# Down and up weights loaded as pairs of tiles into double slots, x ahead of each chunk's last pair, stores held until the last weight load is issued

**Profiler page.** The page is one execution under the profiler, slowest core; times in us unless marked ns, Lnnn a source line. Parts: engine busy times, 40 slices in busy tenths (PEclk is TensorE's granted clock), DMA queues, the critical chain, the costliest instruction groups (busy, mean ns, idle before and its releaser), DMA issues.

```text
span 253.9 us, 1957 instructions
## 1 busy us (share of the span) xinstructions
PE 200.5 (79%) x768; PEld 56.8 (22%) x768; DVE 128.8 (51%) x194; ACT 12.2 (5%) x17; POOL 0.2 (0%) x4
## 2 busy tenths in 40 slices
PE   0576449936981995999999998977777897899993
PEld 0000011201110120444333322221221222133440
DVE  0165614642562266000222249966667866789983
ACT  0000000000000000620150040000000000000000
POOL 0000000000000000000000000000000000000000
PEclk9998757985896599799999999999999999999998
DMA  6999999999999999999999869999999999995997
GB/s 247 426 423 418 428 421 422 418 427 419 425 431 413 418 400 429 422 430 419 423 418 425 324 212 422 364 421 428 427 425 426 428 427 425 430 423 232 422 401 305
DMA packets 14265, 101.86 MB, mean 401 GB/s; under 512 B 1712, under 2 KB 1712, under 8 KB 2864
## 3 DMA queue, kind: packets, MB, share of 16 engines
q1 hardware_dynamic: 10944, 83.89, 79.9%
q10 hardware_dynamic: 3312, 17.85, 17.0%
HBM read 84.95 MB, written 16.78 MB: 401 GB/s over the span
## 4 chain that ended last, share of the span: by engine, by line
PE 49%; DMA 47%; DVE 2%; issue 0%; SPq 0%
PE main_ps L124 22%; DMA ring<-wdu 22%; DMA ring<-wdd 21%; PE gen_ps L114 15%; PE main_ps L136 11%; DMA x_sb<-x 4%; DVE turned L179 1%; DVE wu L186 1%; DVE x_sb L212 0%; SPq L86 0%
## 5 line engine op out<-in xcount | busy, mean ns | idle before, releaser
L114 PE MATMUL gen_ps<-ring,small_sb 128*32 128x512 f32 x512 | 78.7, 692 | 45.6 <-DMA ring<-wdd 26.6
L179 DVE STREAM_TRANSPOSE turned<-gen_ps 128x512 f32<-128x512 f32 x64 | 45.8, 716 | 106.0 <-PE gen_ps L114 105.9
L124 PE MATMUL main_ps<-x_sb,neck 128*128 128x512 f32 x128 | 66.1, 651 | 2.6 <-DMA x_sb<-x 2.6
L136 PE MATMUL main_ps<-neck,wu 128*128 128x512 f32 x128 | 61.3, 612 | 0.7 <-DVE wu L186 0.7
L212 DVE SCALAR_TENSOR_TENSOR x_sb<-main_ps,small_sb,x_sb 128x512 f32<-128x512 f32 x64 | 45.7, 744 | 1.8
L124 PEld LDWEIGHTS main_ps<-x_sb,neck 128*128 128x128 f32 x128 | 23.7, 201 | 47.9 <-issue 47.9
L114 PEld LDWEIGHTS gen_ps<-ring,small_sb 128*32 128x32 f32 x512 | 10.7, 114 | 103.9 <-DMA ring<-wdd 50.0
L136 PEld LDWEIGHTS main_ps<-neck,wu 128*128 128x128 f32 x128 | 22.3, 189 | 40.1 <-issue 26.8
L186 DVE SCALAR_TENSOR_TENSOR wu<-turned,base 128x256 f32<-128x256 f32 x32 | 19.1, 597 | 1.1
L186 DVE SCALAR_TENSOR_TENSOR neck<-turned,base 128x256 f32<-128x256 f32 x32 | 19.1, 596 | 1.1
L228 ACT ACTIVATE neck<-main_ps,small_sb 128x512 f32<-128x512 f32 x16 | 10.9, 687 | 34.6 <-PE main_ps L124 34.6
## 6 DMA issues: line engine op xcount, KB each, us to landing
ring<-wdd SPq DMA_DIRECT2D x32, 1024.0 KB, 9.4
ring<-wdu SPq DMA_DIRECT2D x32, 1024.0 KB, 13.5
x_sb<-x SPq DMA_DIRECT2D x8, 1536.0 KB, 12.4
out<-x_sb ACTq DMA_DIRECT2D x12, 1024.0 KB, 8.8
x_sb<-x SPq DMA_DIRECT2D x4, 1024.0 KB, 19.7
out<-x_sb ACTq DMA_DIRECT2D x7, 512.0 KB, 4.5
wu<-bases ACTq DMA_DIRECT2D x1, 1024.0 KB, 10.3
out<-x_sb ACTq DMA_DIRECT2D x2, 256.0 KB, 3.2
```

The costliest lines, as they stand in the source:

```text
L114: last = nc.tensor.matmul(gen_ps[g % GEN_BANKS][QUAD * j:QUAD * j + QUAD, :], cond_t, ring[:, g % RING, j * BANK:(j + 1) * BANK], start=Tr ...
L124: mm = nc.tensor.matmul(main_ps[b % ACC_BANKS][:, :], neck[:, b, c * NECK:(c + 1) * NECK], x_sb[:, c, b, :], start=(c == 0), stop=(c == DC ...
L136: nc.tensor.matmul(main_ps[acc_bank_of_up(u)][:, :], wu[:, c % 2, b, :], neck[:, b, :], start=True, stop=True).then_inc(up_done, 1)
L179: nc.vector.transpose(turned[:, g % GEN_BANKS, :], gen_ps[g % GEN_BANKS][:, :])\
```

**Starting point.**

| | before |
|---|---|
| time, median of 3 (lowest, highest) | 256.75 us (256.38, 256.86) |
| the profiled execution: time, span | 255.69 us, 253.9 us |
| mean granted TensorE clock | 0.923 |
| busy: PE, DVE, ACT | 200.5 us (79%), 128.8 us (51%), 12.2 us (5%) |
| moved by DMA | 101.86 MB, mean 401 GB/s over the span |
| read, written | 84.95 MB, 16.78 MB |
| the chain of waits, by kind | PE 49%, DMA 47%, DVE 2% |

**Computes.**

```python
dWd = ((cond @ Wdd.T + bdd) * 0.1).reshape(B, BN, D)     # Wdd: (BN*D, H), 33.5 MB
dWu = ((cond @ Wdu.T + bdu) * 0.1).reshape(B, D, BN)     # Wdu: (D*BN, H), 33.5 MB
down = relu(einsum('bld,bnd->bln', x, Wd + dWd) + bd)
up = einsum('bln,bdn->bld', down, Wu + dWu) + bu
return x + up
```

**Patch.** Two neighbouring weight tiles are laid out side by side in DRAM (2 MB a load, 16 KB a partition row). `ring` keeps its size in SBUF, as two double slots in place of four single ones. The down weights have four double slots: these two and two that lie in `x_sb`, in the places of batches 6 to 13 of chunks 2 and 3, which x fills later. Loads of a chunk's first-wave x go ahead of the chunk's last double in place of behind the next chunk's first tile. The up tiles are generated in pairs between the down chunks of the later waves, at other places than before, and all eight of the first chunk's are generated ahead of the last four downs. In the up phase the two `up` of a step go ahead of the step's `generate` (but in the last step of a chunk), and VectorE follows in the same order. Stores carry eight batches (16 KB rows) in chunks 1 and 2 and mostly four in chunks 0 and 3; those from chunk 1 on wait for `generated` to reach the count at which the last weight load is issued, where before those from chunk 2 on waited for the last load to land.

```diff
@@ -13,14 +13,31 @@
 TILE = NQ * BANK
 TILES = NECK * DIM // TILE
 CH_TILES = TILES // DCH
-RING = 4
+BOTH = 2 * TILE
+DOUBLES = TILES // 2
+CH_DOUBLES = DOUBLES // DCH
 WAVES = [(0, 6), (6, 12), (12, 16)]
-GROUP = 4
+GROUP = 8
 DELTA_SCALE = 0.1
+RING = 2
+DOWN_SLOTS = 4
+SPARE = slice(WAVES[1][0], WAVES[1][0] + BOTH // SEQ)
+def slot_of(d):
+    return d % DOWN_SLOTS if d < DOUBLES else (d - DOUBLES) % RING
+def loads_of_slot(d):
+    return d // DOWN_SLOTS + 1 if d < DOUBLES else DOUBLES // DOWN_SLOTS + (d - DOUBLES) // RING + 1
 
 
 def acc_bank_of_up(u):
@@ -43,7 +60,7 @@
 
         neck = sbuf("neck", [P, BATCH, DCH * NECK])
         wu = sbuf("wu", [P, 2, BATCH, P])
-        ring = sbuf("ring", [P, RING, TILE])
+        ring = sbuf("ring", [P, RING, BOTH])
         turned = sbuf("turned", [P, GEN_BANKS, BANK])
         base = sbuf("base", [P, DIM])
         small_sb = sbuf("small_sb", [P, QUAD + 1 + DCH])
@@ -53,12 +70,15 @@
 
         raw = wu[:, 1].rearrange("p b n -> p (b n)").rearrange("p (k n) -> p k n", k=4)
 
+        slots = [ring[:, n, :] for n in range(RING)]
+        slots += [x_sb[:, c, SPARE, :].rearrange("p b l -> p (b l)") for c in range(RING, DOWN_SLOTS)]
         gen_ps = [ctx.enter_context(nc.psum_tensor(f"gen_ps{n}", [P, BANK], f32)) for n in range(GEN_BANKS)]
         main_ps = [ctx.enter_context(nc.psum_tensor(f"main_ps{n}", [P, SEQ], f32)) for n in range(ACC_BANKS)]
 
         bases_loaded = sem("bases_loaded")
         small_loaded = sem("small_loaded")
-        tile_loaded = [sem(f"tile_loaded{n}") for n in range(RING)]
+        tiles_loaded = [sem(f"tiles_loaded{n}") for n in range(DOWN_SLOTS)]
         x_loaded = [[sem(f"x_loaded{w}_{c}") for c in range(DCH)] for w in range(len(WAVES))]
         base_made = sem("base_made")
         generated = sem("generated")
@@ -78,41 +98,51 @@
                 b0, b1 = WAVES[w]
                 sp.dma_start(x_sb[:, c, b0:b1, :], xw[w][c]).then_inc(x_loaded[w][c], 16)
 
-            def load_tile(g):
-
-                if g >= RING:
-                    sp.wait_ge(generated, g - RING + 1)
-                src = wdd[g] if g < TILES else wdu[g - TILES]
-                sp.dma_start(ring[:, g % RING, :], src).then_inc(tile_loaded[g % RING], 16)
+            def load_down(d):
+                if d >= DOWN_SLOTS:
+                    sp.wait_ge(generated, 2 * (d - DOWN_SLOTS) + 2)
+                sp.dma_start(slots[slot_of(d)], wdd[d]).then_inc(tiles_loaded[slot_of(d)], 16)
+            def load_up(e):
+                d = DOUBLES + e
+                before = DOUBLES - DOWN_SLOTS + e if e < RING else d - RING
+                sp.wait_ge(generated, 2 * before + 2)
+                sp.dma_start(slots[slot_of(d)], wdu[e]).then_inc(tiles_loaded[slot_of(d)], 16)
 
             for c in range(DCH):
-                for k in range(CH_TILES):
-                    load_tile(c * CH_TILES + k)
-
-                    if k == 0 and c > 0:
-                        load_x(0, c - 1)
-            load_x(0, DCH - 1)
+                for k in range(CH_DOUBLES):
+                    if k == CH_DOUBLES - 1:
+                        load_x(0, c)
+                    load_down(c * CH_DOUBLES + k)
             load_x(1, 0)
             load_x(1, 1)
-            load_tile(TILES)
+            sp.wait_ge(generated, TILES - 2)
             load_x(1, 2)
-            load_tile(TILES + 1)
+            load_up(0)
+            sp.wait_ge(generated, TILES)
             load_x(1, 3)
-            for c in range(DCH):
-                load_tile(TILES + 2 + c)
+            load_x(2, 0)
+            load_up(1)
+            for c in range(1, DCH):
                 load_x(2, c)
-            for k in range(2 + DCH, TILES):
-                load_tile(TILES + k)
+            for e in range(2, DOUBLES):
+                load_up(e)
 
         @block.tensor
         def _(pe):
             def generate(g):
-                pe.wait_ge(tile_loaded[g % RING], 16 * (g // RING + 1))
+                d = g // 2
+                if g % 2 == 0:
+                    pe.wait_ge(tiles_loaded[slot_of(d)], 16 * loads_of_slot(d))
                 if g >= GEN_BANKS:
                     pe.wait_ge(gen_turned, g - GEN_BANKS + 1)
                 for j in range(NQ):
+                    col = g % 2 * TILE + j * BANK
                     last = nc.tensor.matmul(gen_ps[g % GEN_BANKS][QUAD * j:QUAD * j + QUAD, :], cond_t,
-                                            ring[:, g % RING, j * BANK:(j + 1) * BANK], start=True, stop=True)
+                                            slots[slot_of(d)][:, col:col + BANK], start=True, stop=True)
                 last.then_inc(generated, 1)
 
             def down(w, c, b):
@@ -143,28 +173,38 @@
 
                     if c > 0 and 1 <= k <= ACC_BANKS:
                         down(0, c - 1, k - 1)
-            for b in range(*WAVES[0]):
-                down(0, DCH - 1, b)
+            def down_chunk(w, c):
+                for b in range(*WAVES[w]):
+                    down(w, c, b)
+            def generate_both(e):
+                generate(TILES + 2 * e)
+                generate(TILES + 2 * e + 1)
+            down_chunk(0, 3)
+            down_chunk(1, 0)
+            down_chunk(1, 1)
+            generate_both(0)
+            down_chunk(1, 2)
+            down_chunk(1, 3)
+            generate_both(1)
+            down_chunk(2, 0)
+            down_chunk(2, 1)
+            down_chunk(2, 2)
+            generate_both(2)
+            generate_both(3)
+            down_chunk(2, 3)
             for c in range(DCH):
-                for b in range(*WAVES[1]):
-                    down(1, c, b)
-                if c >= 2:
-                    generate(TILES + c - 2)
-            for c in range(DCH):
-                for b in range(*WAVES[2]):
-                    down(2, c, b)
-                generate(TILES + 2 + c)
-            for k in range(2 + DCH, CH_TILES):
-                generate(TILES + k)
-
-            for c in range(DCH):
+                pe.wait_ge(weights_ready, TILES + (c + 1) * CH_TILES)
                 for k in range(CH_TILES):
-                    if c < DCH - 1:
+                    if c < DCH - 1 and k == CH_TILES - 1:
                         generate(TILES + (c + 1) * CH_TILES + k)
-                    if k == 0:
-                        pe.wait_ge(weights_ready, TILES + (c + 1) * CH_TILES)
                     for b in range(PAIR * k, PAIR * k + PAIR):
                         up(c, b)
+                    if c < DCH - 1 and k < CH_TILES - 1:
+                        generate(TILES + (c + 1) * CH_TILES + k)
 
         @block.vector
         def _(dve):
@@ -202,16 +242,21 @@
             make_base(1)
             for k in range(CH_TILES):
                 up_weights(0, k)
+            def finish(c, b):
+                u = c * BATCH + b
+                dve.wait_ge(up_done, u + 1)
+                nc.vector.scalar_tensor_tensor(out=x_sb[:, c, b, :], in0=main_ps[acc_bank_of_up(u)][:, :],
+                                               scalar=small_sb[:, BU + c:BU + c + 1], in1=x_sb[:, c, b, :],
+                                               op0=ALU.add, op1=ALU.add).then_inc(out_ready, 1)
             for c in range(DCH):
                 for k in range(CH_TILES):
-                    if c < DCH - 1:
+                    if c < DCH - 1 and k == CH_TILES - 1:
                         up_weights(c + 1, k)
                     for b in range(PAIR * k, PAIR * k + PAIR):
-                        u = c * BATCH + b
-                        dve.wait_ge(up_done, u + 1)
-                        nc.vector.scalar_tensor_tensor(out=x_sb[:, c, b, :], in0=main_ps[acc_bank_of_up(u)][:, :],
-                                                       scalar=small_sb[:, BU + c:BU + c + 1], in1=x_sb[:, c, b, :],
-                                                       op0=ALU.add, op1=ALU.add).then_inc(out_ready, 1)
+                        finish(c, b)
+                    if c < DCH - 1 and k < CH_TILES - 1:
+                        up_weights(c + 1, k)
 
         @block.scalar
         def _(act):
@@ -227,18 +272,19 @@
                 act.wait_ge(down_done, b + 1)
                 nc.scalar.activation(neck[:, b, :], main_ps[b % ACC_BANKS][:, :], ACT.Relu, bias=bd_col)\
                     .then_inc(relu_done, 1)
-            for c in range(DCH - 2):
+            for b in range(0, BATCH, 4):
+                store(0, b, 4)
+            act.wait_ge(generated, 2 * (2 * DOUBLES - RING - 1) + 2)
+            for c in range(1, DCH - 1):
                 for b in range(0, BATCH, GROUP):
                     store(c, b, GROUP)
-
-            act.wait_ge(tile_loaded[RING - 1], 16 * (2 * TILES // RING))
-            for b in range(0, BATCH, GROUP):
-                store(DCH - 2, b, GROUP)
-            for b in range(0, BATCH - PAIR, PAIR):
-                store(DCH - 1, b, PAIR)
-            for b in range(BATCH - PAIR, BATCH):
-                store(DCH - 1, b, 1)
```

(11 more changed lines are left out.)

**Forecast.** The prediction took the kernel to be bound by the DMA engines. Its terms, +1 + 3 - 2.9 - 1 - 1.5, summed to -1.4 us, so 255.3 us, with a range of 250.5 to 259 us.

**After the run.** Run time went up by 2.7%.

The changed kernel takes 262.84 us (median of 4, 262.09 to 262.94) against 256.56 us for the kernel before: the ratio is 1.0266, with a 95% interval of 1.0217 to 1.0316. It is slower by 6 to 7 us. The prediction was 255.3 us with a range of 250.5 to 259 us, so the direction was wrong and the time lies outside the range. Runs of the kernel before beside the experiments had medians from 255.2 to 255.8 us.

What follows compares the result with a forecast made beforehand.

Steps and rivals of the forecast that it cites:

- The up phase: In the up phase, engines idle some 0.9 us a double in about five doubles: +4 us, about 1 us won back.
- The turn from down to up weights: Between down and up weights: nearly the same loss as before, about 4.8 us, with the change put at +1 us.
- The hole near 230 us: At 228 to 235 us: a loss of about 2.9 us goes, because stores now overlap the last load.
- The end: At the very end: up to 1 us goes, because a backlog of stores keeps the engines full.
- The rate of longer rows: In the DMA transfers: fewer, longer rows give 0.3 to 0.8% of rate, 1 to 2 us, a guess.
- The way to a slower time: Chunk 0's stores delay doubles without slack, TensorE starves, held stores lengthen the write tail: 258.5 us; slower had 0.32.

**Why the prediction was wrong.**

The main cause of the slower time is that the up weights come in pairs over only two double slots. A slot is filled again only when TensorE has used both of its tiles. With the up weights put back to 1 MB tiles over four single slots, in the same memory and with everything else of the change kept, the kernel took 256.7 us in place of 262.8 us, the time of the kernel before (ratio 1.0007). With the same 1 MB loads, waited for one by one but issued only when both tiles of a pair of slots were used, it took 264.2 us: it is the late release, and not the size of the transfer. The second cause is x ahead of each chunk's last pair of down weights: putting it behind the first pair of the next chunk gave 259.6 us, and both together 252.2 us, which is 1.2% faster than the kernel before. So what remains of the change is good, and these two parts cost more than it gains.

The prediction weighed the transfer time lost or won in each stretch and came to -1.4 us. The two traces differ by +7.2 us of span. Term by term:

- **The up phase, predicted +3 us, measured +7.6 us. This is the step that failed.** The mechanism was named rightly: TensorE needs 5.8 us for two tiles and the transfer 4.9 us, so the DMA engines idle when only loads run. The size was not. It was counted for about five pairs, only from the time when the first chunk's stores were done, as +4 us (five times 0.9 is 4.5), with 1 us taken off. In the trace the engines moved 354 GB/s over the 33 us from 195 to 228 us, close to the 360 GB/s of TensorE's pace, which is 5.5 us lost, and 398 GB/s in the 30 us before that, another 1.9 us, where the prediction had put nothing. There pairs took 10.2 to 14.2 us to land beside the first chunk's stores, and TensorE waited 7.2 us in all for three of them. Nothing shows as won back there. With single slots the engines moved 426 GB/s in the earlier stretch and 419 GB/s from 195 to 205 us, where the changed kernel moved 346. TensorE was busy all through these 10 us in both, so its pace alone isn't what limits loads: with a slot for each tile, the first of each two is filled again 2.9 us sooner.
- **The turn from down to up weights, predicted +1 us, measured +3.1 us.** The prediction saw that two tiles have to be generated behind the last pair, and that the later downs start a few us later: they started at 106.5 in place of 101.65 us. It did not follow this to the loads: every slot then waits those 5 us, and up loads behind the first two pairs wait for TensorE. The engines moved 261 GB/s from 139 to 158 us, where they had moved 319. In the changed kernel with x behind they moved 320. Pairs of down weights alone took 258.95 us with x ahead and 254.5 us with x behind, so it is the place of x and not the pairs. Moving more up tiles into the turn of the kernel before, with its stores held too, brought 404 GB/s there, with the same work for TensorE.
- **The hole near 230 us, predicted -2.9 us, measured -2.8 us.** Right. The hold on the stores (those from the second chunk on wait until the last weight load is issued) alone made the kernel before 0.45% faster (254.05 us).
- **The end, predicted up to -1 us, measured +1.0 us** from 247 us on. The sign was wrong. The held stores are let go 0.01 us after the last pair's load is issued; the pair takes 14.3 us to land beside them and TensorE waits 6.5 us. With the stores held until the pair has landed, the stall went, the stores began later, and the time stayed (262.78 us): behind the last load stand 12.6 MB of stores, 30 us at 425 GB/s, and either way they end about as late. When they can begin is set by when that load is issued, at 222.1 us here.
- **The rate of longer rows, guessed at 1 to 2 us, measured 1.5 us** in the down phase (428 against 421 GB/s over 91.65 us), with packets down from 14265 to 8648 over the whole kernel. Right in size, though no row had shown it: a guess that came true.

The way to a slower time that the prediction named was that the first chunk's stores delay pairs that have no slack, TensorE starves, and the held stores make a longer tail. It was the right kind, with 258.5 us too small a price. The trace bears its start out: TensorE's three waits fall where these stores run. No run took them away, so how much of the loss is theirs isn't shown. With the stores of the second chunk let go early as well the changed kernel took 264.7 and 266.6 us, so more stores beside pairs didn't help.

The Trainium skill, "DMA: Bandwidth & Descriptors", section "Rules for kernel authors", asks for 128 partitions and at least 1 MiB per transfer for the most bandwidth. Both kernels keep to it, so it gave no reason for 2 MB. The runs here agree that 1 MB is nearly enough: going from 1 to 2 MB gained 1.5 us of rate in the down phase, where four slots hold the same number of transfers, and cost 12 us (267.4 us) when done to the up weights alone of the kernel before, where the slots went from four to two.

How a pair's cost splits depends on the kernel. In the kernel before, late release by pairs costs 3 us (258.4 us) and the wait for both tiles to land the other 9 us, of which nearly 5 us are seen in the first up matmul (159.6 against 154.8 us). In the changed kernel, landing tile by tile brought nothing (264.2 us), so late release is its cost. The hold on the stores does not explain the difference (put on both kernels with up pairs, it left 267.4 and 258.6 us). That the change generates its up tiles in twos at the turn is the likely reason, but it wasn't tried by itself. Two things more stay open: why two 1 MB transfers with a joint wait (271.3 and 272.7 us) are worse than one of 2 MB, and whether the length of the stores matters (261.6 us with 1 MB stores in place of 2 MB, within the measurement).

**What to carry to other kernels.**

When a buffer is cut into fewer and larger slots, count the slots and not the bytes: a larger transfer comes free later and lands later, and where the consumer paces the loads this can cost several times what the longer rows gain (here 6.1 us against 1.5 us). A kernel whose bytes are fixed can be judged by a balance of lost transfer time, stretch by stretch; the end then follows from when the last load can be issued plus the stores that stand behind it. At a turn between phases, let the transfer that needs no preparation (here x, worth 3.3 us) land last, and use slots early enough that they never all wait for one long stretch of other work (404 against 294 GB/s at the turn of the kernel before with its stores held).

**What the runs showed of the hardware.**

Weight loads of 2 MB with rows of 16 KB, in place of 1 MB with 8 KB, raised the rate of the down phase from 421 to 428 GB/s, 1.7%; in 1 MB loads 16 KB rows were not tried. Loads of 8 KB rows beside stores ran at 426 and 427 GB/s, as fast as the loads without stores. In the changed kernel a 2 MB load of the up weights landed in 7.6 us at the least and in 14.3 us when stores of 2 MB were issued just behind it on the other queue. Stores alone, from 235 to 247 us, moved 412 GB/s before, in rows of 8 and 4 KB, and the same stretch moved 427 GB/s with the change's rows of 16 and 8 KB, of which the last load took only the first 1.3 us.
